# Attention and channel mix on one core: maxima of the upper row tile in the middle of a step, low terms of the output on GpSimd

## What was changed

A step's maxima of the lower row tile are issued beside the scores of the upper row tile, and then the scores of the lower row tile. In a step with halves (`late`, 15 of the 20) the maxima of the upper row tile are issued when half of the matmuls of `halves` have been; in the five others beside the scores of the lower. VectorE takes the maxima of the upper row tile behind its other work of a late step, or ahead of `turned`. `lo_o` goes from VectorE's step 12 to GpSimd's steps 11 and 12, and `d` of channel half 1 from GpSimd's step 11 to 15.

```diff
 DVE_WORK
-        12: [("lo_o", 0, -1), ("lo_o", 1, -1)],
 POOL_WORK
-        11: [("d", 1, 2)],
+        11: [("lo_o", 0, -1)],
+        12: [("lo_o", 1, -1)],
...
+        15: [("d", 1, 2)],
+    def late(j):
+        return any(begun != finished for begun, finished in PE_WORK.get(j, []))
 GpSimd: work
+                if kind == "lo_o":
+                    pool.wait_ge(o_hi, CH * p + m + 1)
+                    nc.gpsimd.tensor_tensor(mix_k[:, 1, m, :], o_c[:, m, :], mix_k[:, 0, m, :].bitcast(f32),
+                                            ALU.subtract).then_inc(o_split, 1)
 VectorE: maxima, turn
-            def maxima(b, j, parity):
+            def maxima(b, j, parity, u):
...
-                for u in range(2):
-                    dve.wait_ge(max_filled[u], max_count(b, j) + 1)
+                dve.wait_ge(max_filled[u], max_count(b, j) + 1)
...
-                    maxima(b, j, parity)
+                    maxima(b, j, parity, 0)
+                    if not late(j):
+                        maxima(b, j, parity, 1)
                     for kind, m, ahead in DVE_WORK.get(j, []):
                         if has(b + ahead) and not (kind in ("stats", "moments", "ln") and b == -2):
+                            if kind == "turned" and late(j):
+                                maxima(b, j, parity, 1)
                             work(kind, m, b + ahead, (parity + ahead) % 2)
+                    if late(j) and j % GS < GS - 1:
+                        maxima(b, j, parity, 1)
 TensorE: maximum (one matmul of the former maxima), score_of (one of the former scores)
+            def maximum(b, j, parity, u, n):
...
+                if n == 0:
+                    wait(pe, max_drained[u], max_count(b, j))
+                at, at_pair, tile = parts[n]
+                rows_of = slice(HALF * u, HALF * u + SHIFT_ROW)
+                keys = (tile + 1) * P
+                ins = nc.tensor.matmul(top[u][:, at:at + keys], q_stack[side][rows_of, at_pair, tile * P:(tile + 1) * P],
+                                       k_stack[side][rows_of, at_pair, 0:keys], start=True, stop=True)
+                if n == len(parts) - 1:
+                    ins.then_inc(max_filled[u], 1)
+            def score_of(b, j, parity, u, n):
...
+                if u == 1 and n == 0:
+                    if j % GS == 0:
+                        pe.wait_ge(shift_in[j // GS % 2], 64 * (2 * b + j // GS // 2 + 1))
+                    wait(pe, exp_done, NS * b + j)
...
 TensorE: halves, turn
+                passed = False
                 for at, u, n in sorted([(n / len(lower), 0, n) for n in range(len(lower))] +
                                        [(n / len(upper), 1, n) for n in range(len(upper))]):
+                    if at >= 0.5 and not passed:
+                        passed = True
+                        for part in range(2):
+                            maximum(b, j, parity, 1, part)
...
+                if not passed:
+                    for part in range(2):
+                        maximum(b, j, parity, 1, part)
...
-                    maxima(b, j, parity)
-                    if j + 1 < NS:
-                        scores(b, j + 1, parity)
-                    else:
-                        scores(b + 1, 0, 1 - parity)
+                    after = (b, j + 1, parity) if j + 1 < NS else (b + 1, 0, 1 - parity)
+                    for part in range(2):
+                        maximum(b, j, parity, 0, part)
+                        score_of(*after, 1, part)
+                    for part in range(2):
+                        score_of(*after, 0, part)
+                        if not late(j):
+                            maximum(b, j, parity, 1, part)
```

More of the change, by code:

```diff
@@ L576, in work @@
                     nc.vector.tensor_tensor(o_c[:, m, :], o_c[:, m, :], o_inv[:, m, :], ALU.mult).then_inc(o_scaled, 1)
[L577 to L580, removed]
                 if kind == "op":
@@ L613, in maxima @@
                     return
-                for u in range(2):
-                    dve.wait_ge(max_filled[u], max_count(b, j) + 1)
[L616 to L624, removed]
+                dve.wait_ge(max_filled[u], max_count(b, j) + 1)
+                for at, at_pair, tile in max_parts(kind, pair):
+                    keys = (tile + 1) * P
+                    part = top[u][:, at:at + keys]
+                    column = (2 * u + at_pair % 2) * TILES + tile
+                    ins = nc.vector.tensor_tensor_reduce(
+                        out=part, in0=part, in1=causal[:, SEQ - keys:SEQ], scale=1.0, scalar=LOWEST,
+                        op0=ALU.add, op1=ALU.max,
+                        accum_out=maxes[:, (j // GS) % 2, column:column + 1])
+                ins.then_inc(max_drained[u], 1)
             def turn(b, parity):
                 for j in range(NS):
-                    maxima(b, j, parity)
+                    maxima(b, j, parity, 0)
+                    if not late(j):
+                        maxima(b, j, parity, 1)
                     for kind, m, ahead in DVE_WORK.get(j, []):
                         if has(b + ahead) and not (kind in ("stats", "moments", "ln") and b == -2):
+                            if kind == "turned" and late(j):
+                                maxima(b, j, parity, 1)
                             work(kind, m, b + ahead, (parity + ahead) % 2)
+                    if late(j) and j % GS < GS - 1:
+                        maxima(b, j, parity, 1)
                     if b == -1 and j == 3:
@@ L691, in half @@
                 return tokens(dst, m, mix_k, weight["o"], rows_of)
-            def maxima(b, j, parity):
+            def maximum(b, j, parity, u, n):
                 kind, pair = STEPS[j]
                 batch, group, side = max_target(b, j // GS, parity)
-                if not has(batch):
+                parts = max_parts(kind, 2 * group + pair % 2 if kind < 2 else 2 * group)
+                if not has(batch) or n >= len(parts):
                     return
-                if j == NS // 2:
+                if u == 0 and n == 0 and j == NS // 2:
                     pe.wait_ge(q_stacked, STACK_DMAS * (batch + 1))
@@ L702, in maxima @@
                         pe.wait_ge(ones_in[side], 32)
[L703 to L715, removed]
@@ L717, in scores @@
-            def scores(b, j, parity):
-                if not has(b):
-                    return
[L720 to L731, removed]
+                if n == 0:
+                    wait(pe, max_drained[u], max_count(b, j))
@@ new lines, in maximum @@
+                at, at_pair, tile = parts[n]
+                rows_of = slice(HALF * u, HALF * u + SHIFT_ROW)
+                keys = (tile + 1) * P
+                ins = nc.tensor.matmul(top[u][:, at:at + keys], q_stack[side][rows_of, at_pair, tile * P:(tile + 1) * P],
[3 more added lines that the diff above has]
+            def score_of(b, j, parity, u, n):
+                kind, pair = STEPS[j]
+                parts = score_parts(kind, pair)
+                if not has(b) or n >= len(parts):
+                    return
+                if u == 1 and n == 0:
+                    if j % GS == 0:
+                        pe.wait_ge(shift_in[j // GS % 2], 64 * (2 * b + j // GS // 2 + 1))
+                    wait(pe, exp_done, NS * b + j)
+                at, at_pair, tile = parts[n]
+                rows_of = slice(HALF * u, HALF * (u + 1))
+                queries = SEQ - tile * P
+                ins = nc.tensor.matmul(score[:, u, at:at + queries], k_stack[parity][rows_of, at_pair, tile * P:(tile + 1) * P],
+                                       q_stack[parity][rows_of, at_pair, tile * P:SEQ], start=True, stop=True)
+                if u == 0 and n == len(parts) - 1:
+                    ins.then_inc(score_filled, 1)
@@ L794, in transposes, with halves @@
                 ins.then_inc(filled[kind, m], 1)
-            def halves(begun, finished, b):
+            def halves(begun, finished, b, j, parity):
                 lower, upper = half(begun, b, 0), half(finished, b, 1)
@@ L833, in turn @@
                         else:
-                            halves(begun, finished, b)
+                            halves(begun, finished, b, j, parity)
             run(turn)
```

## The program it belongs to

```python
x = L0_attn_X                       # 32 x 512 x 256, float32
xn = _layernorm(x)
# attention, 16 heads of 16, causal
q, k, v = projections of xn
scores = where(causal, (q @ k.T) / 4, -inf)
attn = softmax(scores) @ v          # then the output projection o
# channel mix
x_prev = xn shifted by one token
xr = mu_r * xn + (1 - mu_r) * x_prev;  xk = mu_k * xn + (1 - mu_k) * x_prev
ffn = sigmoid(xr @ W_r.T) * (square(relu(xk @ W_k.T)) @ W_v.T)
return x + o_proj(attn) + ffn
```

## The kernel as it stood

| what | before |
|---|---|
| median of three runs | 1678.05 us |
| the profiled execution | 1680.25 us, span 1678.4 us |
| TensorE busy (matmuls) | 1577.1 us, 94% |
| TensorE weight loads | 1152.2 us, 69% |
| VectorE busy | 1452.7 us, 87% |
| ScalarE, GpSimd busy | 1102.7 us, 66%; 1082.2 us, 64% |
| mean granted TensorE clock | 0.962 |

### One profiled run, no edit

The page is one execution under the profiler, slowest core; times in us unless marked ns, Lnnn a source line. Parts: engine busy times, 40 slices in busy tenths (PEclk is TensorE's granted clock), DMA queues, the critical chain, the costliest instruction groups (busy, mean ns, idle before and its releaser), DMA issues. The chain is left out here.

```text
span 1678.4 us, 46736 instructions
## 1 busy us (share of the span) xinstructions
PE 1577.1 (94%) x16896; PEld 1152.2 (69%) x16896; DVE 1452.7 (87%) x5170; ACT 1102.7 (66%) x1480; POOL 1082.2 (64%) x1577
## 2 busy tenths in 40 slices
PE   4799999999999999999999999999999999999975
PEld 3667777777776777777677777767777777777734
DVE  6679899989998989998999899989899989999861
ACT  3267766767776667676667667666676766677641
POOL 5466676676766667676667767666676766677430
PEclk9799999999999999999999999999999999999976
DMA  4134444334444324444433444443344444234401
GB/s 130 30 89 98 111 116 99 81 87 93 115 110 116 95 71 101 92 115 112 117 84 79 104 91 112 115 112 84 72 108 100 110 117 109 74 84 105 91 22 39
DMA packets 92709, 159.08 MB, mean 95 GB/s; under 512 B 30016, under 2 KB 62912, under 8 KB 92480
## 3 DMA queue, kind: packets, MB, share of 16 engines
q1 hardware_dynamic: 92480, 156.10, 39.0%
HBM read 18.61 MB, written 16.78 MB: 21 GB/s over the span
## 5 line engine op out<-in xcount | busy, mean ns | idle before, releaser
L620 DVE CUSTOM_DVE_ANT_0 top<-top,causal 128x512 f32<-128x512 f32 (+3 forms) x2048 | 946.6, 519 | 153.5 <-PE top L712 145.8
L521 ACT ACTIVATE probs<-score 128x1024 f32<-128x1024 f32 x640 | 656.8, 1026 | 224.5 <-PE score L729 216.8
L421 POOL TENSOR_SCALAR_AFFINE_SELECT probs<-probs 128x256 f32<-128x256 f32 (+1 forms) x896 | 435.5, 501 | 488.4 <-ACT probs L521 487.5
L712 PE MATMUL top<-k_stack,q_stack 63*128 63x512 f32 (+3 forms) x2048 | 403.3, 353 | 42.0 <-DVE maxes L620 37.4
L712 PEld LDWEIGHTS top<-k_stack,q_stack 63*128 63x128 f32 x2048 | 241.1, 188 | 189.6 <-DVE maxes L620 117.1
L729 PE MATMUL score<-q_stack,k_stack 64*128 64x512 f32 (+3 forms) x2048 | 346.2, 337 | 5.1 <-ACT probs L521 5.1
L752 PE MATMUL attn<-probs,v_ones 128*17 128x512 f32 (+3 forms) x4096 | 337.4, 448 | 0.9 <-POOL probs L421 0.9
L620 DVE DVE_READ_ACCUMULATOR2_ANT maxes<- 128x1 f32 x2048 | 289.2, 141 | 0.0
L729 PEld LDWEIGHTS score<-q_stack,k_stack 64*128 64x128 f32 x2048 | 213.5, 192 | 16.3 <-ACT probs L521 7.1
L805 PEld LDWEIGHTS bank<-w_o,mix_k 64*128 64x128 f32 x1536 | 157.7, 200 | 40.5 <-issue 40.0
L805 PE MATMUL bank<-xs,w_q 64*128 64x512 f32 x768 | 173.3, 431 | 11.2 <-POOL xs L381 6.1
(11 more groups left out here) (76 smaller groups left out, 2011.4 us busy)
## 6 DMA issues: line engine op xcount, KB each, us to landing
q_stack<-split_a SPq DMA_DIRECT2D x192, 256.0 KB, 4.5
k_stack<-split_b SPq DMA_DIRECT2D x192, 256.0 KB, 6.0
x_in<-x SPq DMA_DIRECT2D x32, 512.0 KB, 3.9
o_c<-o_cols SPq DMA_DIRECT2D x256, 64.0 KB, 2.3
out<-total SPq DMA_DIRECT2D x32, 512.0 KB, 3.0
q_stack<-shifts SPq DMA_DIRECT2D x512, 2.0 KB
dens<-o_cols SPq DMA_DIRECT2D x128, 8.0 KB
o_inv<-dens SPq DMA_DIRECT2D x64, 16.0 KB
```

Source lines behind the costliest of these rows:

```text
L421: ins = nc.gpsimd.affine_select(out=view, in_=view, compare_op=ALU.is_ge, fill=0.0, base=0, pattern=[[0, view.shape[1]], [1, P]], channel_ ...
L521: nc.scalar.activation(probs[:, (NS * b + j) % NPB, :, :], score[:, :, :], ACT.Exp).then_inc(exp_done, 1)
L620: ins = nc.vector.tensor_tensor_reduce(out=part, in0=part, in1=causal[:, SEQ - keys:SEQ], scale=1.0, scalar=LOWEST, op0=ALU.add, op1=ALU.m ...
L712: ins = nc.tensor.matmul(top[u][:, at:at + keys], qs[rows_of, at_pair, tile * P:(tile + 1) * P], ks[rows_of, at_pair, 0:keys], start=True, ...
```

## A guess before measuring

The prediction took TensorE to bound the kernel, kept waiting by VectorE: 1678 us less 70 us of waits plus 42 us of lost pairing gave 1650 us. It forecast 1648 us, 8 times in 10 between 1605 and 1695 us.

## On the chip

Slower: a run takes 2.0% more time than it did.

The change made the kernel slower: 1708.88 us median (1704.17 to 1718.56, four runs) against 1676.75 us for the kernel before (four runs); the ratio is 1.020, with a 95% interval of 1.015 to 1.025.

The account below looks back on a forecast made before the run.

Parts of the forecast that it names:

- half of 154.5: At matmuls and weight loads where maxima wait for VectorE's `top` drains: 78 us of 154.5 us taken as TensorE's loss.
- moved low terms: Low terms moved: 47.6 us off VectorE; 64 on GpSimd at about 1.2 us add some 77 us, off the path.
- The step that failed: Upper maxima in the middle of the halves spread VectorE's drains over a step; some 70 of the 78 us go.
- The lost pairing: Mid-halves, first of two upper parts runs alone in 11 of 15 late steps: about 42 us; lower scores also unpaired.
- The rival path: Every late step loses a 512-column pair, 110 us, and only 78 us come back: 1710 us; chance of slower 0.28.

## Afterwards

### Why the prediction was wrong

The forecast was 1648 us, faster by 1.8% (its sum gave 1650, with 78 us written for half of 154.5, which is 77; neither slip matters); the kernel takes 1708.88 us and is 2.0% slower. The main cause is the place of the upper row tile's maxima (partitions 64 to 127) in the middle of a step. With that alone undone, in TensorE's order and in VectorE's, and the new pairs and the moved low terms kept, the kernel took 1632.63 us, 76 us less than the change and 2.6% less than the kernel before. In the profiled executions TensorE's idle time fell by 41 us with it, and the busy time of its matmuls by 29 us, at granted clocks of 0.969 and 0.970.

**The step that failed** is the statement that spreading VectorE's drains over a step gives each drain longer before TensorE asks for its buffer, so that some 70 us of TensorE's waits just go. For the waits that it named this held: TensorE's idle time before maxima fell from 154.5 to 61.9 us. It overlooked what a later arrival does to an engine that works its list in order. Upper maxima issued in mid-step reach VectorE in mid-step, and whatever stands behind them in VectorE's list is late too. In two of the 20 steps that is the drain of the bank that the next projection writes. TensorE's idle time there rose from 44.1 to 134.7 us, once a turn each, in pieces of some 0.9 us. And where a step with the middle place is followed by one in which the upper maxima stand at the start, the buffer is asked for again less than a step after it was filled: with the two bank drains put ahead of the maxima the time fell by only 30 us, to 1679.03 us, and idle time before maxima was back at 160.7 us, in pieces such as 0.53 us. With the four steps around these two places taken out of the middle it was 1662.94 us. That is 46 of the 76 us, and almost all of it is idle time (152.4 us in the change, 110.2 us here, busy time 1556.5 and 1551.6 us). The remaining 30 us lie in the other eleven steps that have the middle place, and they are not idle time: with those undone as well it is 111.7 us, while the busy time falls to 1527.1 us.

**The lost pairing, 42 us in the sum**, does not arise where the forecast priced it, but it does arise at the lower scores, which the forecast named without a price. The forecast took it that TensorE issues in order across the two row tiles, so that in the middle of the halves (the projections' matmuls) the first of two upper parts would run alone. In a step of the kernel after with two upper parts (384 and 128 columns) the lower row tile goes on there at its distance of 0.12 us:

```profile
811.08 0.28 PE L820 MATMUL bank<-w_o,mix_k 64*128 64x256 f32 x1
811.08 0.28 PE L820 MATMUL bank<-w_fv,split_a 64*128 64x256 f32 x1
811.20 0.28 PE L820 MATMUL bank<-w_o,mix_k 64*128 64x256 f32 x1
811.20 0.34 PE L720 MATMUL top<-k_stack,q_stack 63*128 63x384 f32 x1
811.31 0.28 PE L820 MATMUL bank<-w_o,mix_k 64*128 64x256 f32 x1
811.38 0.22 PE L720 MATMUL top<-k_stack,q_stack 63*128 63x128 f32 x1
811.43 0.28 PE L820 MATMUL bank<-w_o,mix_k 64*128 64x256 f32 x1
811.43 0.33 PE L820 MATMUL bank<-w_fv,split_a 64*128 64x256 f32 x1
```

`w_o` is the lower row tile, `w_fv` and `top` the upper. The upper tile falls behind by its 512 columns and makes that up beside the next step's lower maxima. A place that does cost a pair is that of the lower scores, in a step where probabilities times values (`attn`) stand between them and the halves. TensorE's timeline of the kernel after in step 18:

```profile
722.00 0.28 PE L738 MATMUL score<-q_stack,k_stack 64*128 64x256 f32 x1
...
722.24 0.45 PE L738 MATMUL score<-q_stack,k_stack 64*128 64x256 f32 x2
722.62 1.05 PE L762 MATMUL attn<-probs,v_ones 128*17 128x512 f32 x8
...
725.35 0.43 PE L738 MATMUL score<-q_stack,k_stack 64*128 64x512 f32 x2
```

and the same step with nothing in the middle:

```profile
692.71 0.40 PE L738 MATMUL score<-q_stack,k_stack 64*128 64x256 f32 x2
...
692.95 0.35 PE L720 MATMUL top<-k_stack,q_stack 63*128 63x384 f32 x1
...
693.13 0.22 PE L720 MATMUL top<-k_stack,q_stack 63*128 63x128 f32 x1
693.30 1.05 PE L762 MATMUL attn<-probs,v_ones 128*17 128x512 f32 x8
...
695.79 0.39 PE L738 MATMUL score<-q_stack,k_stack 64*128 64x512 f32 x1
```

The lower scores at 722.24 have nothing beside them, and `attn` starts 0.62 us after the first score. Without the middle place the upper maxima stand beside those scores, and `attn` starts after 0.59 us all the same. In the kernel after, the upper maxima have then still to be streamed behind `attn`, and the step lasts 3.35 us from its first score to the next step's, against 3.08 us without the middle place, with no idle time shown in either. How much of the 29 us of busy time is such lost pairs was not taken apart: a short wait that lies behind a matmul still streaming counts as busy too. That the busy time fell from 1577.1 us before the change to 1556.5 us does not speak against lost pairs, since the moves to GpSimd alone, with the old order, show 1558.0 us.

**The rival path** to slower, every late step losing a pair, had 1710 us as its time, from 110 us of lost pairs and 78 us of waits given back. The measured time lies there by luck: what the middle place added is 29 us of busy time and 41 us of idle time, and the idle time, the larger part, is not in that path.

**The moved low terms** were right in direction. Made alone, together with the move of `d` on GpSimd, they took 34 us off (1642.04 against 1675.63 us). VectorE sheds 47.6 us of subtractions, and gets part of that back: its product `o_c` now runs beside a subtraction on GpSimd and takes 74.7 us in that kernel, where it took 43.9 us. With the new order the gain does not show: that order alone took 1702.9 us, and with the low terms moved 1708.88 us, with intervals that overlap. Why it does not is not shown.

**Scores asked for earlier**, beside the lower maxima and ahead of the upper, wait for ScalarE 91.4 us where they waited 12.2 us. This was not in the forecast, and it does not explain the loss either: the fastest kernel, with no upper maxima in mid-step, shows 96.1 us of it. Whether its 1632.63 us beat the 1642.04 us of the moved low terms alone is not settled, since the intervals of their ratios overlap (0.970 to 0.978 and 0.975 to 0.982).

### What to carry to other kernels

Before work is moved later on a producer, walk down the consumer's list: all that stands behind that work is late with it, and one of these may be the drain that the producer needs next. Count the distance from a fill to the next request for the same buffer at every junction of two kinds of step, not within one kind; the wait that leaves one line of the trace is to be looked for at the next request. Read the busy time of the bounding engine beside its idle time: here 29 us of what the middle place cost show as no wait. And time the parts of a change apart, since here one part's gain of 2% was hidden under the other's loss.

### What the runs showed of the hardware

**A matmul of one row tile can start ahead of one issued earlier on the other.** In the lines of the halves above, the seventh and eighth lower matmuls of the halves (811.20 and 811.31) start ahead of the second part of the upper maxima (811.38), which the program issues before both. The Trainium skill, "TensorE: Matmul & The Clock Gate", section "The mechanism", says that matmuls start and end in strict program order. Here the starts on two row tiles do not keep it, and the measurement decides.

**A VectorE product of two SBUF operands stands still beside a GpSimd subtraction.** In the kernel with the moves to GpSimd alone, VectorE's two products of a turn:

```profile
727.20 0.69 DVE L581 TENSOR_TENSOR o_c<-o_c,o_inv 128x512 f32<-128x512 f32 x1
...
729.28 1.72 DVE L581 TENSOR_TENSOR o_c<-o_c,o_inv 128x512 f32<-128x512 f32 x1
```

and GpSimd beside the second:

```profile
729.16 1.29 POOL L392 TENSOR_TENSOR mix_k<-o_c,mix_k 128x512 fp32r<-128x512 f32 x1 [1.00 <-ACT mix_k L514]
```

The second product takes 1.72 us instead of 0.69, and ends 0.55 us after GpSimd's subtraction, which had started 0.12 us earlier. The Trainium skill, "SBUF — State Buffer", section "Who interferes with whom", states that a VectorE instruction with two SBUF inputs contends with a GpSimd instruction that reads SBUF; its section "Summary: rules for kernel authors" states that the second of them to issue is blocked until the first has finished. The trace agrees, with those 1.03 us.
